# Norm, integer feed-forward, norm and query/key/value projections as one interleaved program of four-tile blocks

**Profile.** The page is one execution under the profiler, slowest core; times in us unless marked ns, Lnnn a source line. Parts: engine busy times, 40 slices in busy tenths (PEclk is TensorE's granted clock), DMA queues, the critical chain, the costliest instruction groups (busy, mean ns, idle before and its releaser), DMA issues. The chain is left out here.

```text
span 3030.1 us, 58733 instructions
## 1 busy us (share of the span) xinstructions
PE 2632.9 (87%) x17046; PEld 1921.4 (63%) x17111; DVE 1775.5 (59%) x4341; ACT 1470.5 (49%) x4182; POOL 1021.4 (34%) x3014
## 2 busy tenths in 40 slices
PE   3899999999999999999999399565999953999995
PEld 3788888888888888888888255332333321555553
DVE  3666667667766677666776411564665657334435
ACT  1677777767767677777776111132445521111110
POOL 2455656556556566555664200201000002000001
PEclk7999999999999999999999599886999976999998
DMA  1112111111111111111211100102222203000000
GB/s 45 37 47 52 44 47 37 44 47 48 46 46 44 47 44 37 49 47 48 51 37 33 44 0 0 38 0 43 43 43 47 45 9 106 1 0 0 0 0 28
DMA packets 253687, 107.93 MB, mean 36 GB/s; under 512 B 119393, under 2 KB 245729, under 8 KB 253377
## 3 DMA queue, kind: packets, MB, share of 16 engines
q1 hardware_dynamic: 253376, 104.30, 14.7%
HBM read 63.68 MB, written 23.59 MB: 29 GB/s over the span
## 5 line engine op out<-in xcount | busy, mean ns | idle before, releaser
L976 DVE SCALAR_TENSOR_TENSOR dr_conv<-PS,dr_cw,dr_conv 128x256 f32<-128x256 f32 x1185 | 570.7, 482 | 267.0 <-ACT dr_conv L822 236.7
L1114 PE MATMUL PS<-Xc,dr_Wp 128*128 128x262 f32 x1584 | 446.0, 405 | 38.0 <-DMA dr_cw<-in_conv_w 33.5
L1114 PEld LDWEIGHTS PS<-Xc,dr_Wp 128*128 128x128 f32 x1584 | 274.8, 193 | 75.6 <-DMA dr_cw<-in_conv_w 35.1
L2023 PE MATMUL PS<-XT,ex_W 128*128 x640 | 289.9, 597 | 30.6 <-PEq L2010 30.6
L822 ACT ACTIVATE dr_conv<-PS,dr_cw 128x256 f32<-128x256 f32 x395 | 191.1, 484 | 207.0 <-PE PS L1114 207.0
L196 POOL TENSOR_TENSOR n_rstd<-n_rstd,half 128x16 f32<-128x16 f32 x4 | 11.6, 2896 | 780.8 <-DVE n_rstd L165 780.8
L1798 ACT ACTIVATE at_PT<-PS 128x512 f32<-128x512 f32 (+3 forms) x384 | 170.0, 488 | 172.4 <-PE PS L1719 134.4
L1817 DVE TENSOR_REDUCE at_mx<-PS 128x1 f32<-128x128 f32 (+7 forms) x256 | 180.6, 751 | 124.4 <-PE PS L1692 124.4
L726 POOL TENSOR_TENSOR dr_Dm<-dr_Db 32x14 f32<-32x14 f32 (+6 forms) x896 | 224.6, 251 | 83.7 <-DMA dr_Db<-dr_am 23.1
L730 POOL TENSOR_TENSOR dr_Db<-dr_Db,dr_Dm 32x14 f32<-32x14 f32 (+6 forms) x896 | 228.5, 255 | 71.0 <-POOL dr_Dm L726 0.2
L2023 PEld LDWEIGHTS PS<-XT,ex_W 128*128 128x128 f32 x640 | 122.8, 192 | 152.7 <-issue 148.9
(11 more groups left out here) (247 smaller groups left out, 5803.8 us busy)
## 6 DMA issues: line engine op xcount, KB each, us to landing
dr_am<-dr_AM SPq DMA_DIRECT2D x64, 256.0 KB, 2.3
dr_Tm<-dr_t SPq DMA_DIRECT2D x64, 256.0 KB, 2.9
dr_Xm<-dr_x SPq DMA_DIRECT2D x64, 256.0 KB, 3.4
dr_Wp<-in_L_W_qkv SPq DMA_DIRECT2D x96, 64.0 KB, 1.9
at_qs<-at_QP SPq DMA_DIRECT2D x96, 64.0 KB
at_ks<-at_QP SPq DMA_DIRECT2D x96, 64.0 KB
ex_W<-in_w SPq DMA_DIRECT2D x1, 2560.0 KB, 16.5
dr_Wg<-in_L_W_ab SPq DMA_DIRECT2D x18, 128.0 KB, 2.7
```

The lines of the kernel that those rows point to most:

```text
L976: ins = nc.vector.scalar_tensor_tensor(out, src[:, :, j:j + P], cw[:, hh, kind, j:j + 1], out, ALU.mult, ALU.add)
L1114: last = nc.tensor.matmul(bank[i % 2][:, 0:B * CW].rearrange("p (b n) -> p b n", b=B), Wp[:, k, kind, hh, :], Xc[:, (c + 2) % NC, k, :, :] ...
L2023: last = nc.tensor.matmul(bk[:], w[:, k, e, :], XT[:, k, ds(n * 4 * P, 4 * P)], start=(k == 0), stop=(k == KD - 1))
```

**Starting point.**

| | us |
|---|---|
| median of 3 runs | 3031.31 |
| lowest, highest | 3029.29, 3038.23 |
| the profiled execution, its own time | 3031.88 |
| its span in the trace | 3030.1 |
| PE busy in the span | 2632.9 (87%) |
| DVE busy | 1775.5 (59%) |
| ACT busy | 1470.5 (49%) |
| POOL busy | 1021.4 (34%) |

**Computes.**

```python
x = x + _layernorm(delta_rule_out)
h = _layernorm(x)
Wg, Wu, Wd = ((wq.astype(float32) - 128.0) * scale[:, None] for each of gate, up, down)
y = (silu(h @ Wg.T) * (h @ Wu.T)) @ Wd.T          # 256 -> 1024 -> 256
x = x + _layernorm(y)
h = _layernorm(x)
qkv = h @ W_qkv + b_qkv                            # 16 heads of 16
q, k = rotary(q), rotary(k)                        # first 4 of 16 dims
```

**Modification.** The four programs become one, `ffn_to_queries`, which works in rounds over four blocks of four tiles. Round r runs the feed-forward of block r, and beside it n2, the projections, the rotation and the split of block r-1 and n1 of block r+1. The order of every engine is written out. Banks 0 to 3 are shared by the feed-forward's gate and up products and the queries and keys, banks 4 and 5 by the down projection and the values, banks 6 and 7 by the transposes. `yn` and `normed` have two buffers in place of sixteen and four. ScalarE no longer adds the bias: VectorE adds it and multiplies by the table in one operation from PSUM. The values are written to `Yt`. The integer weights come in six pieces through four buffers. `tools.clear()` resets the program's semaphores at its end.

```diff
+NTILES = NC * B
+NBLK = NTILES // 4
+def tile(n, j):
+    return 2 * n + j % 2, j // 2
...
+class BlockNorm:
...
+    def dve_stats_y(self, dve, n, made=None):
...
+    def dve_apply_y(self, dve, n):
+        dve.wait_ge(self.y_rstd, n + 1)
+        for j in range(4):
+            t = 4 * n + j
+            if t >= 2:
+                dve.wait_ge(self.x_added, t - 1)
+            nc.vector.tensor_scalar(self.yn[:, t % 2, :], self.Y(*tile(n, j)), self.mv[:, t, 0:1], self.rstd[:, t:t + 1],
+                                    ALU.subtract, ALU.mult).then_inc(self.y_normed, 1)
+    def dve_stats_x(self, dve, n):
...
+    def dve_norm_x(self, dve, n):
+        dve.wait_ge(self.x_rstd, n + 1)
+        for j in range(4):
+            t = 4 * n + j
+            c, b = tile(n, j)
+            if t >= 2:
+                dve.wait_ge(self.transposed, t - 1)
+            nc.vector.tensor_scalar(self.normed[:, t % 2, :], self.X[:, c, b, :], self.mv2[:, t, 0:1], self.rstd2[:, t:t + 1],
+                                    ALU.subtract, ALU.mult).then_inc(self.x_normed, 1)
+    def pool_y(self, pool, n):
+        pool.wait_ge(self.y_var, n + 1)
+        r = self.rstd[:, 4 * n:4 * n + 4]
+        nc.gpsimd.tensor_tensor(r, r, self.half[:, 0:1].broadcast_to([P, 4]), ALU.pow).then_inc(self.y_rstd, 1)
+        for j in range(4):
+            t = 4 * n + j
+            c, b = tile(n, j)
+            pool.wait_ge(self.y_normed, t + 1)
+            nc.gpsimd.tensor_tensor(self.X[:, c, b, :], self.X[:, c, b, :], self.yn[:, t % 2, :], ALU.add).then_inc(self.x_added, 1)
+    def pool_x(self, pool, n):
...
+    def pe_turn(self, pe, n, free, count):
+        for j in range(4):
+            t = 4 * n + j
+            pe.wait_ge(self.x_normed, t + 1)
+            if j >= 2:
+                pe.wait_ge(self.laid, t - 1)
+            elif free is not None:
+                pe.wait_ge(free, count + j + 1)
+            for k in range(KD):
+                last = nc.tensor.transpose(self.banks[t % 2][:, k * P:(k + 1) * P], self.normed[:, t % 2, k * P:(k + 1) * P], self.ident[:])
+            last.then_inc(self.transposed, 1)
+    def act_lay(self, act, n):
...
 class FfnWeights:
+    PIECES = 6
+    DEPTH = 4
...
-        self.Wi = tools.sb("ff_Wi", [P, 3, KD * FI], I32, ctx)
+        self.Wi = tools.sb("ff_Wi", [P, self.DEPTH, FI], I32, ctx)
+        self.Wf = tools.sb("ff_Wf", [P, 3, KD * FI], F32, ctx)
...
-def int_ffn(nc, tools, bank, XT, Yt, weights):
...
+        for i in range(2):
+            sp.wait_ge(self.made, i + 1)
+            sp.dma_start(self.Wi[:, i, :].rearrange("p (t d) -> p t d", d=D),
+                         A_down[i * half_down:(i + 1) * half_down, :].rearrange("(t p) d -> p t d", p=P)).then_inc(self.piece_loaded[4 + i], 16)
+    def convert(self, engine, act, i):
+        act.wait_ge(self.piece_loaded[i], 16)
+        engine.tensor_scalar(self.Wf[:, i // 2, (i % 2) * FI:(i % 2 + 1) * FI], self.Wi[:, i % self.DEPTH, :], -128.0, None,
+                             ALU.add).then_inc(self.made, 1)
...
-        self.V = tools.sb("at_V", [P, NC, B, AH, AD], F32, ctx)
...
-def queries_keys_values(nc, tools, bank, XT, weights):
...
+def ffn_to_queries(nc, tools, bank, ident, half, X, XT, Yt, ffn, att):
...
+        sg = sb("sg", [P, 2, 4 * P])
+        hT = sb("hT", [P, IT, 4 * P])
+        QF = sb("QF", [P, 2, 4 * P])
+        Qs = sb("Qs", [P, 2, 4 * P])
+        plain = lambda c, b: Yt[:, c, b, :]
+        n1 = BlockNorm(nc, tools, ctx, "n1", ident, half, X, plain, XT, bank[6:8])
+        n2 = BlockNorm(nc, tools, ctx, "n2", ident, half, X, plain, XT, bank[6:8])
...
+        cols = lambda n: slice(n * 4 * P, (n + 1) * 4 * P)
+        per_batch = lambda ap: ap.rearrange("p (b n) -> p b n", b=B)
+        def up_pair(r, i):
+            return 0 if r > 0 and i > 4 else i % 2
+        def qk_pair(n, i):
+            return 1 if n < NBLK - 1 else i % 2
+        with nc.Block() as block:
+            @block.sync
+            def _(sp):
+                ffn.load(sp)
+                att.load(sp)
+            @block.tensor
+            def _(pe):
+                def up(r, i):
+                    if i == 0:
+                        pe.wait_ge(n1.laid, 4 * r + 4)
+                    if r == 0:
+                        if i == 0:
+                            pe.wait_ge(ffn.made, 4)
+                        if i > 1:
+                            pe.wait_ge(h_ready, i - 1)
+                    elif i == 0:
+                        pe.wait_ge(h_ready, 7 if r == 1 else 8 * r)
+                    elif i == 1:
+                        if r == 1:
+                            pe.wait_ge(h_ready, 8)
+                        else:
+                            pe.wait_ge(rotated, 4 * (r - 1))
+                    else:
+                        pe.wait_ge(h_ready, 8 * r + (i - 1 if i < 5 else i))
+                    p = 2 * up_pair(r, i)
+                    for w, bk in ((Wg, bank[p]), (Wu, bank[p + 1])):
                         for k in range(KD):
+                            last = nc.tensor.matmul(bk[:], w[:, k, i * P:(i + 1) * P], XT[:, k, cols(r)], start=(k == 0), stop=(k == KD - 1))
+                    last.then_inc(gu_ready, 1)
+                def down(r, j):
...
+                def queries_keys(n, i):
+                    a, m = i // 2, i % 2
+                    if i == 0:
+                        pe.wait_ge(att.loaded, att.LOADED)
+                        pe.wait_ge(n2.laid, 4 * n + 4)
+                    if n < NBLK - 1:
+                        if i == 0:
+                            pe.wait_ge(h_ready, 8 * (n + 1) + 4)
+                        else:
+                            pe.wait_ge(rotated, 4 * n + i)
+                    elif i == 0:
+                        pe.wait_ge(h_ready, 8 * NBLK)
+                    else:
+                        pe.wait_ge(rotated, 4 * n + i - 1)
+                    p = 2 * qk_pair(n, i)
+                    for part in range(2):
+                        for k in range(KD):
+                            last = nc.tensor.matmul(bank[p + part][:], Wq[:, k, 2 * a + part, m * P:(m + 1) * P], XT[:, k, cols(n)],
                                                     start=(k == 0), stop=(k == KD - 1))
+                    last.then_inc(qk_ready, 1)
+                def values(n, j):
+                    if j >= 2:
+                        pe.wait_ge(v_added, 4 * n + j - 1)
+                    else:
+                        pe.wait_ge(y_scaled, 4 * n + j + 3)
+                    t = 4 * n + j
+                    for k in range(KD):
+                        last = nc.tensor.matmul(bank[4 + j % 2][:, 0:D], XT[:, k, t * P:(t + 1) * P], Wv[:, k, :],
+                                                start=(k == 0), stop=(k == KD - 1))
+                    last.then_inc(v_ready, 1)
+                n1.pe_turn(pe, 0, None, 0)
+                for i in range(IT):
+                    up(0, i)
+                n1.pe_turn(pe, 1, n1.laid, 2)
+                for j in range(4):
+                    down(0, j)
+                for r in range(1, NBLK):
+                    for i in range(5):
+                        up(r, i)
+                    n2.pe_turn(pe, r - 1, n1.laid, 4 * r + 2)
+                    queries_keys(r - 1, 0)
+                    up(r, 5)
+                    queries_keys(r - 1, 1)
+                    up(r, 6)
+                    queries_keys(r - 1, 2)
+                    up(r, 7)
+                    queries_keys(r - 1, 3)
+                    for j in range(4):
+                        values(r - 1, j)
+                    down(r, 0)
+                    down(r, 1)
+                    if r + 1 < NBLK:
+                        n1.pe_turn(pe, r + 1, n2.laid, 4 * (r - 1) + 2)
+                    down(r, 2)
+                    down(r, 3)
+                n2.pe_turn(pe, NBLK - 1, n2.laid, 4 * (NBLK - 2) + 2)
+                for i in range(4):
+                    queries_keys(NBLK - 1, i)
+                for j in range(4):
+                    values(NBLK - 1, j)
+            @block.scalar
+            def _(act):
+                def silu(r, i):
...
+                n1.act_lay(act, 0)
+                act.wait_ge(ffn.scales_loaded, 48)
+                for i in range(IT):
+                    silu(0, i)
+                n1.act_lay(act, 1)
+                for r in range(1, NBLK):
+                    for i in range(5):
+                        silu(r, i)
+                    n2.act_lay(act, r - 1)
+                    cast_hi(r - 1, 0)
+                    silu(r, 5)
+                    cast_mid(r - 1, 0)
+                    cast_hi(r - 1, 1)
+                    silu(r, 6)
+                    cast_mid(r - 1, 1)
+                    cast_hi(r - 1, 2)
+                    silu(r, 7)
+                    cast_mid(r - 1, 2)
+                    cast_hi(r - 1, 3)
+                    cast_mid(r - 1, 3)
+                    if r + 1 < NBLK:
+                        n1.act_lay(act, r + 1)
```

(201 more changed lines are left out.)

149 lines of the change are left out of this document (77 added, 72 removed).

**Effect.** Change in run time: -1.7%.

The changed kernel takes 2983.69 us (median of 4 runs, 2977.30 to 2990.12) beside 3032.33 us for the kernel before on the same chip: a ratio of 0.9831, 95% interval 0.9813 to 0.9848, or 48.6 us less. The profiled execution has a span of 2975.5 us. Its stretch, from the first statistics to the attention's first memset, runs from 1700.1 to 1997.6 us: 297.5 us, where the kernel before took 351.5.

The account below looks back on a forecast made before the run. TensorE's 252 us of work was taken as the stretch's bound; with 17 opening, 18 end, 25 round waits and 8 other losses it came to 320 against 351.5, 31 us less: 3000 us, range 2984 to 3018.

Parts of the forecast that it names:

- That no matmul goes and TensorE's 252 us of work stays: In the rewritten stretch, the change removes no matmul, so TensorE's busy 251.6 us remain.
- That VectorE's work fits beside it: In the rewritten stretch, VectorE's 145 us of work fits beside TensorE's 252.
- The waits in the rounds, 25 us forecast: In the interleaved rounds, VectorE's one order and shared banks stall TensorE: 8 us per round, 25 in all.
- The opening, 17 us forecast: At the start, four tiles instead of sixteen pass the norm; first gate matmul after about 17 us instead of 37.
- The end, 18 us forecast: Behind the rounds, the last block's norm stays exposed, about 13 us, then some 5 us of VectorE's tail.
- The 8 us for slow clock, edges and semaphores: Across the stretch, 8 us lost to the slow clock at the start, block edges and clearing of semaphores.
- That the attention changes only where it reads the values: Behind the stretch, the attention was to change only where it reads the values; no time was given.
- The slower case: In every round, VectorE's order waits for norm chains, 18 us or more instead of 8; 3045 us; slower given 0.04.

**Why the kernel gained more than was forecast.**

The kernel was forecast at 3000 us, in a range of 2984 to 3018, and took 2983.7, just below it. The direction was right, and so was the idea that TensorE's idle time at the borders goes; the waits left inside the rounds were put at twice what they are, so the gain came out too small: 31 us forecast, 48.6 by the medians, 54.0 in the stretch by the traces.

**Main cause.** In the stretch between the delta rule and the attention TensorE stood idle for 99.9 of 351.5 us, and stands idle for 44.0 of 297.5 now, with the same 252 to 254 us of work. The idle time went in three places: the opening (31.3 to 11.0 us), the second norm (27.3 to 9.7) and the split (30.1 to 10.7 for all that is left at the end). The two norms were tested one by one; the split put back as a program of its own was not, and its share rests on the idle times. With the second norm put back in front of its round's products the stretch grew by 34.7 us, three gaps of 9.65 us and a slower clock behind each. With the first norm of all sixteen tiles put back ahead of the first product it grew by 24.3 us. With blocks kept but the products of two blocks no longer interleaved it grew by 24.0 us: the work in blocks alone brings at least 30.0 of the 54.0 us, the interleaving at most the other 24.0. The three growths don't add up to the gain: the version with the first norm up front has a longer opening than the kernel before (43.0 us beside 37.5), and in the one without interleaving TensorE waits 13.15 us per block of projections for a norm whose last step I had put behind VectorE's fourth rotation.

**That no matmul goes and TensorE's 252 us of work stays** was right: 253.6 us busy.

**That VectorE's work fits beside it** was right: a full round has 35.65 us of VectorE in 66.06. With the split's two subtractions left out of VectorE, 5.1 us per round, a round shortened by only 2.2 us.

**The waits in the rounds, 25 us forecast, were the step that failed most.** They were put at 8 us for each of the three rounds in which one block's feed-forward is interleaved with the projections of the block before. They came to 4.6 + 4.6 + 2.7 = 11.9 us. The forecast gave prices but no sum that leads to 8, and its 0.77 us for an add is GpSimd's; VectorE's additions take 0.42. I had charged for there being one pair of PSUM banks for each kind of product; that costs nothing between pairs, since a pair of the other kind takes 3.43 us and VectorE's rotation, which empties the banks, only 1.5 of them. What remains in a full round is the values' wait for VectorE's additions behind the fourth rotation, 2.49 us, and four waits of 0.35 to 0.71 us. With the split's two subtractions left out of VectorE the waits of a full round fell from 4.6 to 2.5 us, so they do hang on VectorE's queue. I had added up VectorE's queue without setting it against the matmuls that run meanwhile. 13 us of the miss.

**The opening, 17 us forecast,** took 13.2. Moreover its 2.2 us of transposes were already in the 252, so its idle time is 11.0: 6 us of the miss. The two powers on four columns in it took 1.01 and 1.39 us, against an estimate of 1.6 each.

**The end, 18 us forecast,** was near: 9.7 us for the last block's norm, 5.7 for the values' wait behind the last rotation and 0.5 between the transposes and the first product, 15.9 in all. It is the largest idle part left, with the opening.

**The 8 us for slow clock, edges and semaphores** are 7.1 by the traces: 4.4 us from the last product to the attention's first memset, 0.7 in the first block's feed-forward and 2.0 more busy time than before. Together: 320 - 13 - 6 - 2 - 1 is 298, beside the measured 297.5.

**That the attention changes only where it reads the values** missed 1.6 us. Behind the stretch the kernel before needs 979.5 us, the changed one and its variants 977.5 to 978.1. TensorE now stands idle for 22.8 us ahead of the attention and not for 48.2, and its clock rises sooner. Windows of the kernel before, whose first attention product starts at 2068.7 us, and of the kernel after, where it starts at 2015.9 (length in us, busy us and instructions of matmuls, weight loads, VectorE, ScalarE and GpSimd, granted clock, DMA share, GB/s):

```profile
2093.70:2098.70 5.00, 4.85 (x21) 2.28 (x20) 2.92 (x5) 2.57 (x7) 0.00 (x0) 0.50 0.00 0
2098.70:2103.70 5.00, 5.00 (x28) 1.93 (x28) 2.64 (x4) 1.71 (x4) 0.00 (x0) 0.91 0.01 3
```

```profile
2030.90:2035.90 5.00, 3.65 (x25) 2.51 (x25) 1.57 (x3) 3.09 (x4) 0.00 (x0) 0.50 0.34 55
2035.90:2040.90 5.00, 4.56 (x22) 1.86 (x22) 1.93 (x5) 4.12 (x10) 0.00 (x0) 0.78 0.00 0
2040.90:2045.90 5.00, 4.63 (x29) 1.89 (x31) 4.31 (x6) 2.65 (x6) 0.00 (x0) 1.00 0.00 0
```

0.50 is the lower level, 1.2 GHz, and 1.00 the full 2.4. In both kernels the clock is 0.50 in every window of the attention ahead of these. Before, the upper level comes between 30 and 35 us behind the first product, after the change between 20 and 25, and TensorE's busy time behind the stretch is 805.1 us where it was 807.7. That the shorter pause is the cause was not tested by itself.

**The slower case,** norm chains that hold up every round for 18 us or more, did not come: five gate-up pairs, 17.3 us of matmuls, cover the chain. Its 3045 us rested in part on a slower tail without a size, for 10 us more in each of three rounds give 3030. Where the norm was put ahead of the five pairs, it cost 11.6 us per round on average, and the kernel was still faster than before (0.9955, 0.9935 to 0.9975).

**What to carry to other kernels.**

Where two programs in a row leave the same engine idle at their borders, count its idle time at each border and see what is left with the work in blocks: the first block's opening and the last block's end remain, the rest can go. A forecast of waits in such a pipeline needs each queue set against the matmuls that run meanwhile: a single pair of buffers costs nothing while its reader is done sooner than the other product takes. Look at the end too, where 9.7 us of norm and 5.7 us of a values' wait are left at the last block.

**What the runs showed of the hardware.**

- The 9.65 us gaps cost more than their length. With the second norm put ahead of a round's matmuls, so that TensorE stood idle for one such gap, the granted clock behind it was 0.50 for 4.6 us, and the five gate-up pairs took 18.54 us and not 17.33. Later in the same round, behind a wait of 2.49 us, two values' products ran at 0.53 and took 3.67 us; in the changed kernel the same wait stands at the same place, but the clock stayed at 1.00 and they took 1.99. The Trainium skill says in "TensorE: Matmul & The Clock Gate", Part 1, that an idle array falls to the lower clock; the trace agrees, with a mean granted clock of 0.91 in such a round and 1.00 in one without the gap.
- Executions of one kernel reach the stretch at different times: the changed kernel at 1700.1 us once and at 1688.3 us again, its variants as late as 1714.5, though their code ahead of it is the same. The windows from 500 to 1300 us of the execution that came at 1688.3, and of the one at 1714.5 (products not interleaved), show a granted clock of 1.00 and of 0.98, and 6383 and 6228 matmuls done. What sets the clock of an execution is open:

```profile
500.00:1300.00 800.00, 775.12 (x6383) 674.62 (x6417) 560.85 (x1514) 583.72 (x1820) 481.11 (x1517) 1.00 0.18 45
```

```profile
500.00:1300.00 800.00, 770.66 (x6228) 669.67 (x6260) 547.24 (x1473) 572.11 (x1777) 472.27 (x1481) 0.98 0.18 44
```

  That spread of 26 us is half of the gain, while the stretch itself repeated within 0.1 us: a change in one stage is measured best in that stage.
- The power on GpSimd took 1.0 to 1.4 us for four columns, 2.0 for eight in the delta rule, and 2.9 for sixteen: the ones on four columns are cheaper than the 1.6 us that I had put.
